# Graph convolutions on one Trainium2 core: sums by pairs of units, in column blocks of 384 instead of 192

**Profile.** How to read it: one execution, slowest core, us unless ns; L and a number is a source line. 1 busy time by engine, 2 the same in 40 slices (tenths; PEclk the granted TensorE clock), 3 DMA queues, 4 the chain that set the end, 5 groups by cost and what they waited for, 6 DMA issues and landing times. The chain is left out here.

```text
span 2352.2 us, 43432 instructions
## 1 busy us (share of the span) xinstructions
PE 1688.2 (72%) x13383; PEld 970.3 (41%) x13384; DVE 1093.6 (46%) x1947; ACT 760.0 (32%) x2383; POOL 1241.2 (53%) x1297
## 2 busy tenths in 40 slices
PE   6367788787888577877877858882676676667765
PEld 4134444444444334444443434451344444444444
DVE  7423334333334143444443434341666666666667
ACT  6400011100111011111111111121566666666766
POOL 2356566565664455555554545415555555556551
PEclk9968788988888878788878878786777877887878
DMA  7778878777786677777777767637688888888883
GB/s 217 276 258 288 291 259 270 265 268 265 262 270 206 207 255 262 247 261 256 250 259 256 231 231 242 234 105 268 214 267 268 267 272 268 268 265 267 268 267 104
DMA packets 139994, 585.27 MB, mean 249 GB/s; under 512 B 30615, under 2 KB 32751, under 8 KB 139945
## 3 DMA queue, kind: packets, MB, share of 16 engines
q0 software_dynamic: 100272, 497.49, 64.2%
q1 hardware_dynamic: 32563, 67.72, 8.7%
q10 hardware_dynamic: 7110, 19.43, 2.2%
HBM read 534.42 MB, written 50.12 MB: 249 GB/s over the span
## 5 line engine op out<-in xcount | busy, mean ns | idle before, releaser
L708 POOL DMA_INDIRECT ring_c<-table,slot_c x834 | 803.0, 963 | 657.4 <-issue 225.4
L1204 POOL DMA_INDIRECT ring<-table,slot x417 | 412.9, 990 | 296.7 <-issue 101.7
L1455 PE MATMUL ps_acc<-ring,hot_f 128*32 128x195 f32 x3136 | 270.4, 385 | 193.2 <-issue 145.9
L958 DVE TENSOR_TENSOR hots<-iota,units 128x256 f32<-128x256 bf16 x102 | 43.1, 424 | 534.5 <-remote 139.8
L1349 ACT ACTIVATE ring<-ring,weight x1152 | 279.0, 335 | 0.6
L1455 PEld LDWEIGHTS ps_acc<-ring,hot_f 128*32 128x32 f32 x3136 | 142.6, 124 | 317.1 <-issue 232.7
L1621 DVE TENSOR_TENSOR ring<-ring,ps_w 128x3120 f32 x72 | 242.6, 3397 | 15.4 <-issue 10.2
L901 PE MATMUL ps_yb<-weights,sum_tb 128*128 128x512 f32 (+1 forms) x576 | 218.5, 540 | 27.8 <-issue 26.5
L901 PE MATMUL ps_ya<-weights,sum_ta 128*128 128x512 f32 (+1 forms) x576 | 196.0, 497 | 0.0
L906 PE MATMUL ps_sum0a<-ring_c,hots 128*32 128x192 f32 x1600 | 134.1, 360 | 72.7 <-issue 63.0
L906 PE MATMUL ps_sum1a<-ring_c,hots 128*32 128x192 f32 x1536 | 135.1, 363 | 69.0 <-issue 68.8
(11 more groups left out here) (296 smaller groups left out, 2083.7 us busy)
## 6 DMA issues: line engine op xcount, KB each, us to landing
ring_c<-table,slot_c POOLq DMA_INDIRECT x834
table<-weights SPq DMA_DIRECT2D x25, 396.0 KB
table<-nodes SPq DMA_DIRECT2D x25, 384.0 KB
table<-nodes ACTq DMA_DIRECT2D x25, 384.0 KB
turned_table<-weights SPq DMA_DIRECT2D x25, 384.0 KB
nodes<-in_x ACTq DMA_DIRECT2D x24, 384.0 KB
turned_g<-turned_table SPq DMA_DIRECT2D x24, 384.0 KB
out_x<-nodes SPq DMA_DIRECT2D x24, 384.0 KB
```

The source lines that it names most:

```text
L708: eng.indirect_dma_start(out=ring[:, t * QH + k, :], out_offset=None, in_=table, in_offset=bass.IndirectOffsetOnAxis(ap=slot[t][:, k:k + 1 ...
L958: eng.tensor_tensor(hots[k][:, :, :].rearrange("p (s c) d -> p s c d", c=CPU), iota0[:, :].unsqueeze(1).unsqueeze(2).to_broadcast([P, 2, C ...
L1204: eng.indirect_dma_start(out=ring[:, b * RB + at * FROW:b * RB + (at + 1) * FROW], out_offset=None, in_=table3, in_offset=bass.IndirectOff ...
L1455: last = eng.matmul(acc_of(s, g), hot_f[:, c, s * UD:(s + 1) * UD], ring[:, x0 + g * GW:x0 + (g + 1) * GW], start=False, stop=True, skip_g ...
```

**Old kernel.**

| | us |
|---|---|
| median of three timed executions | 1828.44 |
| lowest, highest | 1825.75, 1831.21 |
| span of the profiled execution | 2352.2 |

**Reference program.**

```python
h = jnp.maximum(_layernorm(x, axis=-1), 0.0)
# gcn_conv, twice, relu between; src and dst with a loop for each node added
norm = dinv[src] * dinv[dst]
h = x @ W.T
msg = h[src] * norm[:, None]
out = jax.ops.segment_sum(msg, dst, num_segments=n_nodes) + b
x = x + out2
# attention layer: hh = relu(layernorm(x)) as 12 heads of 64
ft = jnp.einsum('nhd,ed->nhe', hh, W_fc)
e = leaky_relu(a1[src] + a2[dst]);  ee = jnp.exp(e - segment_max(e, dst)[dst])
agg = jax.ops.segment_sum((ee / denom[dst])[:, :, None] * ft[src], dst)
x = x + relu(res + agg)
```

**Modification.** The 768 feature columns of a unit's sum are kept in two blocks of 384 instead of four of 192. A unit uses two of the four groups of 32 partitions, and two units (a pair) share one bank of `ps_sum`. TensorE waits for the rows of both units and takes their columns in turn, with two matmuls of 32 by 384 for each column. ScalarE copies `ps_x` to `natural` in eight pieces of 32 by 384, laid out as `ps_sum`, so that VectorE adds all own rows with one instruction; the transposes are four of 64 partitions instead of two of 128. The loads of the weights follow the new order of features. `unit_done` is signalled for both units at the end of a pair.

```diff
--- before.py
+++ after.py
@@ -53,6 +53,7 @@
 QMAX = NT + E // CAP
 UR = QB * US * UC
 GB = D // US
+GF = D // 2
 LU = -(-LAST // UD)
 OUT = 8192
 TABLE = QC + US * UC // 2
@@ -256,7 +257,8 @@
                         if r0 + full * P < r1:
                             eng.dma_start(nodes[0:r1 - r0 - full * P, g * XG + full, :], x[r0 + full * P:r1, :]).then_inc(s_x[g], 16)
                     for g in range(US):
-                        eng.dma_start(weights1[g * UD:(g + 1) * UD, :, :], w1t[g * GB:(g + 1) * GB, :].rearrange("(b i) n -> i b n", i=UD)).then_inc(s_w[0], 16)
+                        f0 = g % 2 * GF + g // 2 * GB
+                        eng.dma_start(weights1[g * UD:(g + 1) * UD, :, :], w1t[f0:f0 + GB, :].rearrange("(b i) n -> i b n", i=UD)).then_inc(s_w[0], 16)
                     eng.wait_ge(u_packed, 1)
                     eng.dma_start(packed[0:FRONT].rearrange("(a c) -> a c", a=1), pad[:, 0:FRONT]).then_inc(u_stored, 16)
                     eng.dma_start(packed[FRONT + E:FRONT + E + TAIL].rearrange("(a c) -> a c", a=1), pad[:, :]).then_inc(u_stored, 16)
@@ -696,9 +698,15 @@
                 def units_of(j):
                     return LU if isinstance(j, int) and j == NT - 1 else US
 
-                def block_of(par, s, g):
-                    c0 = (s // 2) * 512 + (s % 2) * GB
-                    return ps_sum[par][g * UD:(g + 1) * UD, c0:c0 + GB]
+                def quarter(s, half):
+                    r0 = (s % 2 * 2 + half) * UD
+                    return slice(r0, r0 + UD)
+
+                def block_of(par, s, half):
+                    return ps_sum[par][quarter(s, half), s // 2 * 512:s // 2 * 512 + GF]
+
+                def sums_of(par):
+                    return ps_sum[par][:, :].rearrange("p (b c) -> p b c", b=2)[:, :, 0:GF]
                 with nc.Block() as block:
 
                     @block.gpsimd
@@ -733,7 +741,8 @@
                             eng.dma_start(biases[0][:, :], b1.rearrange("(a n) -> a n", a=1).to_broadcast([P, D])).then_inc(s_w[0], 16)
                             for g in range(US):
                                 eng.wait_ge(s_tr, g + 2)
-                                eng.dma_start(weights[1][g * UD:(g + 1) * UD, :, :], w2t[g * GB:(g + 1) * GB, :].rearrange("(b i) n -> i b n", i=UD)).then_inc(s_w[1], 16)
+                                f0 = g % 2 * GF + g // 2 * GB
+                                eng.dma_start(weights[1][g * UD:(g + 1) * UD, :, :], w2t[f0:f0 + GB, :].rearrange("(b i) n -> i b n", i=UD)).then_inc(s_w[1], 16)
                             eng.dma_start(biases[1][:, :], b2.rearrange("(a n) -> a n", a=1).to_broadcast([P, D])).then_inc(s_w[1], 16)
                         else:
                             eng.wait_ge(s_b, 1)
@@ -819,7 +828,10 @@
                                 eng.wait_ge(extra_done, end + 1)
                                 if not isinstance(j, int) or j >= 1:
                                     eng.wait_ge(s_used, j)
-                                eng.activation(natural[:, :], ps_x[:, 0:D], ACT.Copy).then_inc(s_nat, 1)
+                                for s in range(US):
+                                    for half in range(2):
+                                        last = eng.activation(natural[quarter(s, half), s // 2 * GF:(s // 2 + 1) * GF], ps_x[s * UD:(s + 1) * UD, half * GF:(half + 1) * GF], ACT.Copy)
+                                last.then_inc(s_nat, 1)
                             if not first:
                                 if has(j, 3):
                                     features_out(j - 3)
@@ -901,9 +913,10 @@
                                     last = eng.matmul(product(jj)[:, c0:c0 + n], turned(jj)[:, k, :], w[:, k, c0:c0 + n], start=(k == 0), stop=(k == KB - 1))
                             last.then_inc(s_y, 1)
 
-                        def add(par, s, hot, rows, start=False):
-                            for g in range(US):
-                                last = eng.matmul(block_of(par, s, g), hot, rows[:, g * GB:(g + 1) * GB], start=start, stop=True, skip_group_check=True)
+                        def add(par, s, c):
+                            for half in range(2):
+                                last = eng.matmul(block_of(par, s, half), hots[s // 2][:, s % 2 * CPU + c, :], ring[:, s * CPU + c, half * GF:(half + 1) * GF],
+                                                  start=False, stop=True, skip_group_check=True)
                             return last
 
                         def step(j, par):
@@ -912,12 +925,16 @@
                                 eng.sem_inc(passed, 1)
 
                                 def visit(q):
-                                    for s in range(units_of(j)):
-                                        eng.wait_ge(hot_ready[s // 2], q + 1)
-                                        eng.wait_ge(rows_in[s], q * (16 * CPU) + 16 * CPU)
-                                        for c in range(CPU):
-                                            last = add(par, s, hots[s // 2][:, (s % 2) * CPU + c, :], ring[:, s * CPU + c, :])
-                                        last.then_inc(unit_done[s], 1)
+                                    for pair in range(units_of(j) // 2):
+                                        both = (2 * pair, 2 * pair + 1)
+                                        eng.wait_ge(hot_ready[pair], q + 1)
+                                        for s in both:
+                                            eng.wait_ge(rows_in[s], q * (16 * CPU) + 16 * CPU)
+                                        for c in range(CPU - 1):
+                                            for s in both:
+                                                add(par, s, c)
+                                        for s in both:
+                                            add(par, s, CPU - 1).then_inc(unit_done[s], 1)
                                     eng.wait_ge(hot_ready[2], q + 1)
                                     eng.wait_ge(extra_in, q * 16 + 16)
                                     eng.wait_ge(s_nat, j * 2 + 2)
@@ -973,17 +990,15 @@
 
 
                                 eng.wait_ge(s_nat, j * 2 + 3)
-                                for s in range(units_of(j)):
-                                    for g in range(US):
-                                        block_ = block_of(par, s, g)
-                                        last = eng.tensor_tensor(block_, block_, natural[s * UD:(s + 1) * UD, g * GB:(g + 1) * GB], ALU.add)
-                                last.then_inc(s_used, 1)
+                                sums = sums_of(par)
+                                eng.tensor_tensor(sums, sums, natural[:, :].rearrange("p (b c) -> p b c", b=2), ALU.add).then_inc(s_used, 1)
                                 eng.wait_ge(s_used, j + 1)
                                 if not isinstance(j, int) or 1 <= j < NT - 1:
                                     eng.wait_ge(s_y, j + 1)
-                                for b in range(2):
-                                    last = eng.transpose(turned(j)[:, :, b * 2 * UD:(b + 1) * 2 * UD].rearrange("p k (s d) -> p s k d", d=UD),
-                                                         ps_sum[par][:, b * 512:b * 512 + 2 * GB].rearrange("p (s k d) -> p s k d", s=2, d=UD))
+                                for odd in range(2):
+                                    for to in range(2):
+                                        last = eng.transpose(turned(j).rearrange("p k (b s d) -> p b k s d", b=2, d=UD)[to * PH:(to + 1) * PH, :, :, odd, :],
+                                                             sums[odd * PH:(odd + 1) * PH, :, to * GB:(to + 1) * GB].rearrange("p b (k d) -> p b k d", d=UD))
                                 last.then_inc(s_tr, 1)
                                 if not isinstance(j, int) or j + 2 < NT:
                                     eng.wait_ge(s_tr, j + 1)
```

**Effect.** The edit cost 5.4% of the run time.

The changed kernel takes 1928.17 us (1924.21 to 1929.85) against 1829.33 us of the kernel before in the same measurement: a ratio of 1.0543, 95% interval 1.0525 to 1.0562, or about 99 us more.

A forecast was written before the change was run, and what follows sets the result against it. GpSimd's gathers, 1.25 us each, were taken to set the pace of the timed 1828.4 us; TensorE's -10 and the layer ends' +4 sum to -6, giving 1822 us, range 1782 to 1848 (faster 0.40, same 0.32, slower 0.28).

The forecast's parts named there:

- beside the path: ScalarE's and VectorE's changed time per tile delays nothing except at the ends of the two layers, +2 us each, +4.
- Their price: ScalarE's one copy of 0.811 us a tile becomes eight of perhaps 0.4, about +2.4 us a tile.
- the wider matmuls: TensorE, both convolutions: 47 ns per 192-column record falls to about 41; 40 us over 50 tiles, a quarter counted, -10 us.
- The other side: Second convolution: first unit released 1.5 us later, gathers start late, 0.7 us a tile over 25 tiles, 1846 us; slower 0.28.
- the gathers' pace of 1.25 us: GpSimd in both convolutions: one gather follows the next after 1.25 us, 834 + 417 gathers making 1564 us.
- the slowed profiled execution: Profile of the kernel before: span 2352.2 us against 1828.4 timed, so most of TensorE's slow stretches belong to it alone.
- up to some 30 us for GpSimd's waits: Whole timed run: only some 30 us can be waits of GpSimd, beyond the about 1797 us accounted for.
- VectorE's saving: VectorE's 16 adds of 0.367 us a tile become one of about 0.9, about -5 us a tile.

**Why the prediction was wrong.**

The prediction was 1822 us, with 40% on faster; the time is 1928 us, and the kernel is 5.4% slower, outside the range of 1782 to 1848.

**The main cause: two things that came with the pairing hold up TensorE's loop, above all in the second convolution.** Eight ScalarE copies instead of one cost about half of the loss, and waiting and signalling by pairs about a third. Put alone into the kernel before, the eight copies cost 49 us and the pairs 33 us; together 84 us of 99. With one copy again in place of the eight, the changed kernel gives back 53 us.

GpSimd asks for a unit's rows again when TensorE signals that it has used them. So a longer loop of TensorE becomes a wait of GpSimd, whose 17 gathers a tile, 1.25 us each, had set the pace with 21.25 us. From one product to the next TensorE takes 22.0 us in the kernel before and 25.4 after the change (means of 7 and 5 tiles from 900 us on). GpSimd's waits for TensorE's sums, 7.6 us in all in the kernel before, are 38.9 us with the pairs alone, 53.4 with the eight copies alone and 98.6 after the change: up by 31, 46 and 91 us, where the times are up by 33, 49 and 99. Between the first gather of the second convolution and its last, the copies alone add 45 us and the pairs alone 26; another 6 of the pairs' cost lie in the first convolution.

**The step that failed: the copies are not "beside the path".** The prediction put ScalarE's extra time beside the path except at the ends of the layers. In the second convolution ScalarE's instructions go in order: the copy of `ps_x`, then the features of the tile three back, then the transposed rows of the tile two back. TensorE can't start its transposes before the features have left `ps_y`. The kernel before, profiled again, has the copy done as TensorE ends its feature products, and the transposes follow at once:

```profile
1028.35 1.51 PE L878 MATMUL ps_yb<-weights 128*128 128x132 f32 x12
1028.55 0.81 ACT L822 ACTIVATE naturalb<-ps_xb 128x768 f32<-128x768 f32 x1
...
1029.70 0.17 ACT L803 ACTIVATE weights<-ps_yb 128x6 f32<-128x6 f32 x1
...
1030.08 1.05 PE L888 MATMUL ps_yb<-ident,weights 128*128 128x128 f32 x6 [0.22 <-ACT a L804]
...
1031.26 8.01 PE L901 MATMUL ps_yb<-weights,sum_tb 128*128 128x512 f32 x24
```

After the change:

```profile
1038.98 1.51 PE L890 MATMUL ps_yb<-weights 128*128 128x132 f32 x12
...
1039.18 3.93 ACT L833 ACTIVATE naturalb<-ps_xb 32x384 f32<-32x384 f32 x8 [2.19 <-PE ps_xb L942]
...
1043.13 0.49 ACT L811 ACTIVATE weights<-ps_yb 128x384 f32<-128x384 f32 x1
...
1043.90 1.33 PE L900 MATMUL ps_yb<-ident,weights 128*128 128x128 f32 x6 [3.41 <-ACT a L813]
...
1045.20 9.17 PE L913 MATMUL ps_yb<-weights,sum_tb 128*128 128x512 f32 x24
```

The copies take 3.93 us instead of 0.81, and TensorE idles 3.41 us in this tile and 98.2 us over the convolution. It is then slower as well: its product takes 9.17 us instead of 8.01. The granted clock was 1.00 (2.4 GHz, the upper of TensorE's two levels; 0.50 is the lower, 1.2 GHz) in the work just ahead of the idle stretch, 0.60 in the transposes behind it and 0.69 in the first 3.8 us of the product (third figure from the end):

```profile
1045.20:1049.00 3.80, 3.80 (x7) 1.74 (x7) 0.00 (x0) 1.20 (x2) 2.84 (x3) 0.69 0.95 299
1049.00:1054.30 5.30, 5.30 (x20) 3.23 (x18) 0.00 (x0) 0.21 (x1) 2.84 (x3) 1.00 0.97 378
```

In the kernel before it was 1.00 throughout this stretch. When the same eight copies were moved behind the feature copies and the copies of the transposed rows, TensorE waited 0.21 us there, its product took 8.01 us, and the kernel took 1875.7 us, as with one copy (1874.75). That shows that it is their place, not their work. The Trainium skill, "TensorE: Matmul & The Clock Gate", section "Architectural detail: the array is 16× 32×32, not 1× 128×128", says that ScalarE runs as a strict first-in, first-out queue. The trace agrees: the feature products end at 1040.49 us, but their first copy (L811) starts at 1043.13, when the eight copies are through.

**Their price was near.** The prediction gave ScalarE eight copies of perhaps 0.4 us in place of one of 0.81, 2.4 us more a tile; they are eight of 0.48, 3.1 us more. A copy of 128 by 384 on the same engine takes 0.49 us (L802), so a quarter of the partitions saves nothing; in these rows the time goes by the elements in a partition, and eight pieces of 384 stream four times as many as one of 768.

**TensorE gained nothing from the wider matmuls.** The prediction set 47 ns a record of 192 columns before against 41 after, and counted 10 us for it. At a granted clock of 1.00, 64 records of 192 columns take 2.81 us before and 32 records of 384 take 2.79 us after: 44 and 87 ns each, the same columns in the same time. So halving the number of instructions saved TensorE no time.

**The other side was seen, and sized too small.** The prediction's strongest way to slower was that pairs release late and start late in the second convolution, 18 us, 1846 us in all. Pairs alone measured 33 us. The term counted the late release at 0.7 us a tile. With pairs alone a last pair took 4.27 us behind its landing where one unit had taken 1.51: 1.30 us more for the second unit, and 1.46 us more because the granted clock stood at 0.50 in the first 2.17 us after 4.54 us of idling. The prediction had no term for the clock. Then the product and the next first pair come later, and with them the signal that GpSimd needs for the next tile.

**What held.** The reading that the timed kernel goes at the gathers' pace of 1.25 us and that most of TensorE's slow stretches belong to the slowed profiled execution was right: the second profile of the same kernel has a span of 1824.0 us, and the gathers of the second convolution take 533 us against 417 times 1.25 = 521. The prediction left up to some 30 us for GpSimd's waits; they were 7.6 us. From so few it should have gone on: there is next to nothing to win, and the question is how much slack TensorE's loop has. VectorE's saving, 16 additions of 0.367 us for one of 0.97, bought nothing that shows: the changed kernel takes 1874.75 us with eight additions of 0.57 us and one copy, and 1875.7 with one addition and the eight copies late.

**What stays open.** About 15 us are neither copies nor pairs. The transposes on VectorE went from 2 in 1.05 us to 4 in 2.36, and VectorE's layer norm of the tile comes behind them. The traces point that way: ScalarE, which has the norm ahead of the copies of `ps_x` in its queue, waits 75.7 us for the norm in the changed kernel and 29.4 us with pairs and eight copies but two transposes; TensorE's wait before its own transposes is 98.2 and 69.7 us in these two. But the four transposes were not tried alone, so their share is not shown. Nor were waiting by pairs and signalling by pairs tried apart.

**What to carry to other kernels.**

- Where one engine sets the pace and the others keep up with little slack, look for what a change adds to the others' queues, ahead of what somebody waits for. Saved instructions on an engine with slack buy nothing, and 3 us a tile of copies in the wrong place cost 49 us. Put late work behind the copies that free a buffer.
- Waiting for larger portions of a ring leaves more work behind the last landing, and handing it back in larger portions lets the first places go later; count both ends.
- A profile whose span is far from the timed execution is a profile of another schedule. Take from it durations and the pace of single engines, and no waits; a second profile costs little.

**What the runs showed of the hardware.**

- ScalarE copies from PSUM took 0.48 us for 32 by 384, 0.49 for 128 by 384 and 0.81 for 128 by 768.
- Two matmuls of 384 columns in two groups of 32 array columns, taken in turn for two units, and four of 192 in four groups run equally fast: 2.79 and 2.81 us for the same work at a granted clock of 1.00.
- TensorE's idling was paid for twice. After 3.41 us of idling its granted clock was 0.60 in the transposes and 0.69 in the first 3.8 us of a product that took 9.17 us; after 0.22 us of idling it was 1.00, and the product took 8.01. Over the second convolution the clock was 0.94 before the change, 0.91 with the pairs alone, 0.86 with the eight copies alone and 0.88 after the change.
